# Seven empty turns of the expert loop ahead of the first expert, on TensorE of a gated cross-attention and mixture-of-experts kernel

## The chip, the core and the metric

The kernel runs on one core of a Trainium2 chip. The metric is device time in microseconds (us), from three runs: 1955.55, 1956.10 and 1956.96, median 1956.1.
## What is computed

Two layers over 4096 tokens of width 512. First cross-attention with 16 heads over 128 context rows, then a mixture of 16 experts, two per token, with a capacity of 640 tokens per expert. In short:

```python
x = x + tanh(g_xattn) * attention(layernorm(x), ctx, ctx)
logits = layernorm(x) @ router_w.T + router_b
vals, idx = top_k(logits, 2);  gates = softmax(vals)
pos   = position of the token in its expert's list           # running count over tokens
kept  = pos < 640
packed[e] = the tokens of expert e, padded with zeros to 640
h   = gelu(packed[e] @ w1[e] + b1[e])                        # 512 -> 2048
out = h @ w2[e] + b2[e]                                      # 2048 -> 512
x = x + tanh(g_ffn) * sum over the token's two experts of gate * out
```

## The kernel before

**Two phases.** Phase 1 does attention, the second layer norm and the routing for groups of 512 tokens. It ends with a table in DRAM: for each expert 640 slots, each with a token's number and its gate. Phase 2 is a loop over the 16 experts on every engine. GpSimd writes the last group's table entries (L639), loads the table of expert 0 (L683) and gathers its rows as five tiles of 128 tokens (L689). TensorE turns each tile (L1216, four transposes), ScalarE and VectorE split it into a high and a low part (L894, L1790), and then TensorE multiplies by w1 (L945 to L947, three products for each) and by w2 (L1262 to L1264).

**Arms.** An expert with few tokens needs fewer columns. VectorE counts the steps of 64 tokens for each expert into `n_steps` (L1770), and TensorE has seven copies of the expert's code, the arms, for 4, 5, 6, 7, 8, 9 and 10 steps. The functions `up`, `down_first`, `down` and `last_downs` are written out once for each arm, inside a loop over pairs of hidden blocks. At each turn of the loop over experts (L1356) the sequencer takes a tree of branches in `choose` (L1351, L1353) to the arm that fits, and at the end of the arm it branches to the one place where the loop counts up (L1356) and branches back. The other engines have no arms.

**Order around the change.** After its last product of phase 1 (L1177) TensorE drains and signals `phase1_done` (L1209), waits until VectorE and ScalarE have signalled too (L1210), turns the five tiles of expert 0 (`turn_row`, L1216), each as its gather lands, loads the first number of steps (L1330) and enters the loop. In this trace expert 0 goes through the arm of 6 steps, expert 1 through 7, expert 2 through 9; all seven arms are used by some expert, the arm of 4 only by expert 14. At the end of an expert, `last_downs` mixes the last products by w2 with the turning of the next expert's five tiles; the next expert's first product by w1 waits for four of these tiles to be split (L1232).

Of the kernel before, what the change touches and what calls it, by code (L numbers as in the profile page):

```python
# [44 lines left out]
E = 16  # L45
# [3 lines left out]
ST = CAP // P  # L49
# [10 lines left out]
ARMS = (4, 5, 6, 7, 8, 9, 10)  # L60
# [138 lines left out]
def build(nc, x, ctxT, gx, gf, wqT, bq, wkT, bk, wvT, bv, woT, bo, rwT, rb, w1, b1, w2, b2, out):  # L199
# [4 lines left out]
    with ctx:  # L204
        def sem(name):
            return ctx.enter_context(nc.semaphore(name))
# [11 lines left out]
        n_steps = ctx.enter_context(nc.sbuf_tensor("n_steps", [P, E + 1], I32))  # L218
# [165 lines left out]
        phase1_done = sem("phase1_done")  # L384
# [24 lines left out]
        xg_split = sem("xg_split")  # L409
# [58 lines left out]
        def tiles_of(n, u):  # L468

            if n * STEP > NARROW:  # L470
                starts = [main_start(u) + i * P if i < HALF // P else rest_start(u) + i * P - HALF for i in range(ST)]
                return [(i, min(P, n * STEP - i * P), start, 1) for i, start in enumerate(starts)]
            tiles = -(-n * STEP // P)
            return [(i, min(P, n * STEP - i * P), main_start(u) + i * P, 1 if i < tiles - 1 else 1 + ST - tiles)
                    for i in range(tiles)]
# [464 lines left out]
        def _(pe):  # L940
# [266 lines left out]
            end_logits(G - 1)  # L1207
            end_counts(G - 1)
            pe.drain().then_inc(phase1_done, 1)  # L1209
            pe.wait_ge(phase1_done, 3)  # L1210

            def turn_row(e, i, nothing_halved=False):

                pe.wait_ge(gathered[i], 16 * e + 16)
                for c in range(DC):
                    ins = pe.transpose(psum[:, ROW_BANKS[i], c * P:(c + 1) * P], xg[:, i, c * P:(c + 1) * P],  # L1216
                                       ident[:])
                    if c == 0 and nothing_halved:
                        ins.then_inc(half_added, 1)
                ins.then_inc(xg_turned, 1)  # L1220
# [21 lines left out]
            def half_products(at, k, tile, first):  # L1242

                block = tile[0] - 2
                pe.wait_ge(half_split, at)
                y, both = psum[:, HALF_BANK, :], half_rows[:, k, block, :]
                pe.matmul(y, both, w2_h[:, k, :], start=first, stop=False, skip_group_check=not first)  # L1247
                return pe.matmul(y, both, w2_l[:, k, :], start=False, stop=True, skip_group_check=not first)  # L1248

            def fold_half(e, tile):  # L1250

                i, rows, _, counts_for = tile
                pe.wait_ge(half_copied, e + 1)
                pe.matmul(psum[0:rows, i, :], fold[:], half_sums[:], start=True, stop=True)\
                    .then_inc(odd_rows, counts_for)

            def down_tile(k, tile, first):
                i, rows, start, counts_for = tile
                hh, hl = h_h[:, k, start:start + rows], h_l[:, k, start:start + rows]
                wh, wl = w2_h[:, k, :], w2_l[:, k, :]  # L1260
                y = psum[0:rows, i, :]
                pe.matmul(y, hh, wh, start=first, stop=False, skip_group_check=not first)  # L1262
                pe.matmul(y, hh, wl, start=False, stop=False, skip_group_check=not first)  # L1263
                ins = pe.matmul(y, hl, wh, start=False, stop=True, skip_group_check=not first)  # L1264
                if k == 1:
                    ins.then_inc(odd_rows, counts_for)
                return ins
# [27 lines left out]
            def last_downs(e, n):  # L1295
                pe.wait_ge(h_gelu, e * FU + (UPL + FU - 1))
                turn_row(e + 1, 0)
                pe.wait_ge(h_gelu, e * FU + (UPL + FU))
                tiles = tiles_of(n, 1)
                halved = tiles[-1][1] < P  # L1300
                turn_row(e + 1, 1)
                turn_row(e + 1, 2, nothing_halved=not halved)
                pe.wait_ge(w2_split, e * FU + (UPL + FU))
                pe.wait_ge(h_split, e * FU + (UPL + FU))
                if halved:
                    half_products((e + 1) * FU, 1, tiles[-1], False).then_inc(half_added, 1)
                for tile in tiles[:-2]:
                    down_tile(1, tile, False)
                if len(tiles) == 2:
                    down_tile(1, tiles[0], False)  # L1310
                pe.wait_ge(xg_split, (e + 1) * ST + 1)
                turn_row(e + 1, 3)
                if len(tiles) > 2:
                    down_tile(1, tiles[-2], False)
                pe.wait_ge(xg_split, (e + 1) * ST + 2)
                turn_row(e + 1, 4)
                if halved:
                    fold_half(e, tiles[-1])
                else:
                    if tiles[-1][0] == HALF_BANK:  # L1320
                        pe.wait_ge(half_copied, e + 1)
                    down_tile(1, tiles[-1], False)

            for i in range(ST):
                if i > 2:
                    pe.wait_ge(xg_split, i - 2)
                turn_row(0, i)

            steps_reg = pe.alloc_register("steps_of_next")
            pe.reg_load(steps_reg, n_steps[0:1, 0:1])  # L1330

            def expert(e, n):
                first = e * FU
                with pe.Fori(e * FU, (e + 1) * FU, UPL) as at:
                    up(e, at, 0, n)
                    with pe.If(at > first):
                        down(at, 1, n)
                    up(e, at, 1, n)
                    with pe.If(at == first):
                        down_first(e, n)  # L1340
                    with pe.Else():
                        down(at, 0, n)
                pe.reg_load(steps_reg, n_steps[0:1, bass.ds(e + 1, 1)])
                last_downs(e, n)

            def choose(e, found, arms):
                if len(arms) == 1:
                    expert(e, arms[0])
                    return
                half = len(arms) // 2  # L1350
                with pe.If(found <= arms[half - 1]):  # L1351
                    choose(e, found, arms[:half])
                with pe.Else():  # L1353
                    choose(e, found, arms[half:])

            with pe.Fori(0, E) as e:  # L1356
                choose(e, pe.snap(steps_reg), ARMS)

        @block.vector  # L1360
# [541 lines left out]
```

## Time and profile before

| what | value |
|---|---|
| median of three runs | 1956.1 us |
| the profiled execution's own time | 1956.03 us |
| its span, first to last instruction | 1954.3 us |
| PE busy | 1837.4 us (94%) |
| DVE, ACT, POOL busy | 1225.2, 1135.1, 489.0 us |
| phase 2 on TensorE | from 515.4 us to the end |

TensorE is busy for nearly all of phase 2, so what matters there is when it is not. The view of waits names what ended an idle stretch of an engine; "issue" stands for time in which it waited for nothing that the profile shows, such as its own sequencer. The chain of waits follows the work that ended last. Transfers of instructions have DMA queues of their own in the profile; queue q8 moves blocks of 16 KB (20 packets, 0.33 MB).

### The profile page before, as it was taken

How to read it: one execution, taken by the hardware profiler on the slowest of the kernel's cores; microseconds unless marked ns; L12 is line 12 of the kernel's file. 1: busy time of each engine (PE TensorE's matmuls, PEld its weight loads, DVE VectorE, ACT ScalarE, POOL GpSimd, SP SyncE). 2: the span in 40 equal slices, each digit the busy share in tenths (PEclk: the TensorE clock that was granted, in tenths of full speed). 3: DMA queues.
4: the chain of work that ended last, by engine and by line, in shares of the span. 5: the costliest groups of instructions: out<-in, count | busy, mean ns of one | idle time of the engine just before them, and what ended most of it. 6: DMA issues, size and time to landing. Idle time of an engine off the chain costs nothing.

```text
span 1954.3 us, 31185 instructions
## 1 busy us (share of the span) xinstructions
PE 1837.4 (94%) x9682; PEld 1557.1 (80%) x9683; DVE 1225.2 (63%) x3245; ACT 1135.1 (58%) x2439; POOL 489.0 (25%) x351
## 2 busy tenths in 40 slices
PE   7899999996499999999999999999999999999996
PEld 5677777774397889889988988888888888998895
DVE  8678888875366644774485468565656556448643
ACT  5777777772265544764475467665555555448543
POOL 2434445554403030321033021211303031103301
PEclk9999999997599999999999999999999999999998
DMA  6022222113335242553165244543525253426512
GB/s 232 28 81 87 86 86 75 65 61 128 99 129 146 108 124 86 145 162 113 64 188 149 81 112 162 166 137 133 148 93 160 86 151 102 123 86 187 149 61 27
DMA packets 84087, 225.06 MB, mean 115 GB/s; under 512 B 12674, under 2 KB 13314, under 8 KB 84051
## 3 DMA queue, kind: packets, MB, share of 16 engines
q1 hardware_dynamic: 63138, 181.18, 26.5%
q0 software_dynamic: 20912, 43.42, 10.7%
q8 instruction: 20, 0.33, 0.1%
q14 instruction: 17, 0.13, 0.0%
HBM read 184.04 MB, written 40.52 MB: 115 GB/s over the span
## 4 chain that ended last, share of the span: by engine, by line
PE 82%; DVE 9%; issue 4%; ACT 2%; POOL 1%; DMA 1%; DVEq 0%; SPq 0%; POOLq 0%; ACTq 0%
PE banks L945 14%; PE banks L947 14%; PE banks L946 14%; PE banks L1262 10%; PE banks L1263 10%; PE banks L1264 10%; PE banks L1216 2%; PE banks L1010 2%; PE banks L1247 1%; PE banks L1248 1%; ACT prob L753 1%; PE banks L1022 1%; DVE stats L1396 1%; DVE nmax L1459 1%; DVE y_w L1825 1%
## 5 line engine op out<-in xcount | busy, mean ns | idle before, releaser
L1799 DVE TENSOR_TENSOR h_l<-h_f,h_h 128x768 fp32r<-128x768 f32 (+2 forms) x272 | 247.1, 911 | 549.5 <-ACT h_h L901 548.8
L900 ACT ACTIVATE h_f<-banks,b_cur 128x768 f32<-128x768 f32 (+2 forms) x272 | 235.4, 866 | 459.4 <-PE banks L947 459.1
L945 PE MATMUL banks<-xT_h,w_h 128*128 128x384 f32 (+4 forms) x1344 | 445.2, 331 | 7.9 <-issue 6.5
L947 PE MATMUL banks<-xT_h,w_l 128*128 128x384 f32 (+4 forms) x1344 | 444.0, 330 | 0.0
L946 PE MATMUL banks<-xT_l,w_h 128*128 128x384 f32 (+4 forms) x1344 | 443.4, 330 | 0.0
L709 POOL DMA_INDIRECT out_rows<-y_w,tab_cur x80 | 142.0, 1775 | 976.7 <-DVE y_w L1825 962.1
L1262 PE MATMUL banks<-w_h,h_h 128*128 128x512 f32 x896 | 354.9, 396 | 7.2 <-DVE h_l L1799 6.9
L1263 PE MATMUL banks<-w_l,h_h 128*128 128x512 f32 x896 | 351.1, 392 | 0.0
L1264 PE MATMUL banks<-w_h,h_l 128*128 128x512 f32 x896 | 349.8, 390 | 0.0
L945 PEld LDWEIGHTS banks<-xT_h,w_h 128*128 128x128 f32 x1344 | 254.8, 190 | 34.5 <-DVE xT_l L1790 7.9
L946 PEld LDWEIGHTS banks<-xT_l,w_h 128*128 128x128 f32 x1344 | 254.7, 190 | 16.8
L947 PEld LDWEIGHTS banks<-xT_h,w_l 128*128 128x128 f32 x1344 | 254.9, 190 | 10.5
L890 ACT ACTIVATE w_h<-raw_w 128x512 fp32r<-128x512 f32 x258 | 162.9, 631 | 130.5 <-PE banks L1264 96.7
L901 ACT ACTIVATE h_h<-banks,b_cur 128x768 fp32r<-128x768 f32 (+2 forms) x272 | 233.2, 858 | 0.0
L753 ACT ACTIVATE prob<-banks,nmax 128x128 f32<-128x128 f32 x512 | 179.8, 379 | 46.0 <-DVE nmax L1459 45.5
L1262 PEld LDWEIGHTS banks<-w_h,h_h 128*128 128x128 f32 x896 | 168.6, 188 | 39.0 <-DVE h_l L1799 8.4
L1264 PEld LDWEIGHTS banks<-w_h,h_l 128*128 128x128 f32 x896 | 168.4, 188 | 36.6
L1263 PEld LDWEIGHTS banks<-w_l,h_h 128*128 128x128 f32 x896 | 168.9, 188 | 27.7
L1784 DVE TENSOR_TENSOR w_l<-raw_w,w_h 128x512 fp32r<-128x512 f32 x258 | 176.6, 685 | 8.9 <-ACT w_h L890 8.3
L645 POOL TENSOR_TENSOR prob<-prob,rinv 128x1024 f32<-128x1024 f32 x64 | 121.3, 1896 | 240.2 <-DVE rinv L1467 240.2
L1778 DVE TENSOR_TENSOR w_l<-raw_w,w_h 128x512 fp32r<-128x512 f32 x258 | 176.2, 683 | 0.2 <-ACT w_h L878 0.2
L878 ACT ACTIVATE w_h<-raw_w 128x512 fp32r<-128x512 f32 x258 | 162.7, 631 | 8.4 <-DVEq L1772 8.4
(207 smaller groups left out, 2614.2 us busy)
## 6 DMA issues: line engine op xcount, KB each, us to landing
raw_w<-in_w SPq DMA_DIRECT2D x258, 512.0 KB, 4.1
out_rows<-x SPq DMA_DIRECT2D x33, 256.0 KB, 3.0
xr<-in_x SPq DMA_DIRECT2D x8, 1024.0 KB, 8.1
x_sb<-in_x SPq DMA_DIRECT2D x7, 1024.0 KB, 6.1
xn_rows<-xn SPq DMA_DIRECT2D x28, 256.0 KB, 2.2
b_sb<-in_b SPq DMA_DIRECT2D x16, 256.0 KB, 10.5
xg<-xn_rows,tab_next POOLq DMA_INDIRECT x85, 3.9
xn_rows<-x SPq DMA_DIRECT2D x5, 256.0 KB, 3.3
```

The lines of the kernel that those rows point to most:

```text
L753: ins = act.activation(prob[:, j % 2, h, :], psum[:, 2 * (j % 2) + bank, (h % HQ) * KEYS:(h % HQ + 1) * KEYS], ACT.Exp, bias=nmax[:, j % 2 ...
L900: act.activation(h_f[:, u % 2, cols], h_filling(u)[:, cols], ACT.Gelu, bias=bias)
L901: return act.activation(h_h[:, u % 2, cols], h_filling(u)[:, cols], ACT.Gelu, bias=bias)
L945: pe.matmul(dst, ah, bh, start=(i == 0), stop=False)
L946: pe.matmul(dst, ah, bl, start=False, stop=False)
L947: ins = pe.matmul(dst, al, bh, start=False, stop=(i == n - 1))
L1262: pe.matmul(y, hh, wh, start=first, stop=False, skip_group_check=not first)
L1263: pe.matmul(y, hh, wl, start=False, stop=False, skip_group_check=not first)
L1264: ins = pe.matmul(y, hl, wh, start=False, stop=True, skip_group_check=not first)
L1778: dve.tensor_tensor(w1_l[:, n], raw1[:, r, n * D:(n + 1) * D].rearrange("p (c n) -> p c n", c=DC), f32(w1_h[:, n]), ALU.subtract).then_inc ...
L1784: dve.tensor_tensor(w2_l[:, n], raw2[:, r, n * D:(n + 1) * D], f32(w2_h[:, n]), ALU.subtract).then_inc(w2_split, 1)
L1799: return dve.tensor_tensor(h_l[:, u % 2, cols], h_f[:, u % 2, cols], f32(h_h[:, u % 2, cols]), ALU.subtract)
```

## The change

TensorE's part of phase 2 alone changes. The loop gets 7 + 16 turns. In turns 0 to 6 the register with the number of steps runs from 4 to 10, so each turn takes another arm's path through `choose`; a new branch at the head of the arm (`arm`) jumps over the expert's code to a register move at the arm's end, and the turn goes to the loop's count. The wait for `phase1_done`, the load of the first number of steps and the turning of expert 0's tiles move into the loop, where they run at turn 7 behind another new branch (`first_turns`). The number of the expert gets a register of its own, which each real turn counts up. No product, transfer or wait of the other engines changes.

```diff
             pe.drain().then_inc(phase1_done, 1)
-            pe.wait_ge(phase1_done, 3)
...
-            for i in range(ST):
-                if i > 2:
-                    pe.wait_ge(xg_split, i - 2)
-                turn_row(0, i)
-
             steps_reg = pe.alloc_register("steps_of_next")
-            pe.reg_load(steps_reg, n_steps[0:1, 0:1])
-
-            def expert(e, n):
+            expert_reg = pe.alloc_register("expert_now")
+
+            def first_turns():
+                pe.wait_ge(phase1_done, 3)
+                pe.reg_load(steps_reg, n_steps[0:1, 0:1])
+                for i in range(ST):
+                    if i > 2:
+                        pe.wait_ge(xg_split, i - 2)
+                    turn_row(0, i)
+
+            def expert(n):
+                e = pe.snap(expert_reg, min_val=0, max_val=E - 1)
                 first = e * FU
...
                 last_downs(e, n)
-
-            def choose(e, found, arms):
+                pe.reg_add(expert_reg, expert_reg, 1)
+
+            def arm(turn, n):
+
+                with pe.If(turn >= len(ARMS)):
+                    expert(n)
+                with pe.Else():
+                    pe.reg_mov(steps_reg, min(n + 1, ARMS[-1]))
+
+            def choose(turn, found, arms):
                 if len(arms) == 1:
-                    expert(e, arms[0])
+                    arm(turn, arms[0])
                     return
...
-            with pe.Fori(0, E) as e:
-                choose(e, pe.snap(steps_reg), ARMS)
+            pe.reg_mov(steps_reg, ARMS[0])
+            pe.reg_mov(expert_reg, 0)
+            with pe.Fori(0, len(ARMS) + E) as turn:
+                with pe.If(turn == len(ARMS)):
+                    first_turns()
+                choose(turn, pe.snap(steps_reg), ARMS)
```

The next rows are TensorE's instructions in the program before, from the last products of phase 1 to the first product of the first arm (TENSOR_LOAD loads a register, ISA and REGISTER_ALU compute registers; moves and pure waits are not listed).

```order
L1176 MATMUL banks<-chosen,strict_upper 128x64
L1177 MATMUL banks<-chosen,ones 128x64
L1216 MATMUL banks<-ident,xg 128x128 x20
L1330 TENSOR_LOAD n_steps
L1356 UNCONDITIONAL_BRANCH
L1356 ISA
L1351 COMPARE_AND_BRANCH x2
L1334 ISA
```

The same place in the changed program, whose line numbers differ by up to 13:

```order
L1176 MATMUL banks<-chosen,strict_upper 128x64
L1177 MATMUL banks<-chosen,ones 128x64
L1369 UNCONDITIONAL_BRANCH
L1370 COMPARE_AND_BRANCH
L1328 TENSOR_LOAD n_steps
L1215 MATMUL banks<-ident,xg 128x128 x20
L1370 UNCONDITIONAL_BRANCH
L1362 COMPARE_AND_BRANCH x2
L1352 COMPARE_AND_BRANCH
L1335 ISA
```

The load of the number of steps and the twenty transposes now stand inside the loop, behind the branch of L1370, and each arm has the branch of L1352 at its head.

The end of the last arm and of the loop, before:

```order
L1264 MATMUL banks<-w_h,h_l 128x512
L1353 UNCONDITIONAL_BRANCH
L1356 REGISTER_ALU
L1356 COMPARE_AND_BRANCH
L204 UNCONDITIONAL_BRANCH
```

And in the changed program:

```order
L1263 MATMUL banks<-w_h,h_l 128x512
L1348 REGISTER_ALU
L1352 UNCONDITIONAL_BRANCH
L1354 UNCONDITIONAL_BRANCH
L1369 REGISTER_ALU
L1369 COMPARE_AND_BRANCH
L204 UNCONDITIONAL_BRANCH
```

Each arm now ends with the count of the expert (L1348) and its branch out (L1352); the empty turns arrive behind it, at a move that is not listed and the branch of L1354.

## Rows read from the trace of the kernel before

**Rows 1.** Page: the span, and the queue that loads TensorE's instructions.
```profile
span 1954.3 us, 31185 instructions
...
q8 instruction: 20, 0.33, 0.1%
```

**Rows 2.** Waits of PE: us in total, times, longest us.
```profile
PE banks L1216 <- DMA xg<-xn_rows,tab_next: 27.8, 3, 27.2
...
PE banks L945 <- issue: 6.5, 2, 3.4
```

**Rows 3.** Chain of waits, expert 0's tiles: start us, us, what.
```profile
518.26 1.13 PE banks L1216 x4
...
519.41 0.60 ACT xT_h L894
...
520.04 0.70 DVE xT_l L1790
520.74 1.07 PE banks L1216 x4
...
522.65 0.68 PE banks L945
```

**Rows 4.** Chain of waits, from expert 0 to expert 1.
```profile
596.74 2.74 issue
...
599.94 0.20 PE banks L946
...
600.79 0.37 PE banks L946
```

**Rows 5.** Chain of waits, from expert 1 to expert 2.
```profile
683.97 2.77 issue
```

**Rows 6.** Branches by line: ns min/median/max, first and last start us.
```profile
L1353 PEldq COMPARE_BRANCH  x4: 169/169/3763, 594.2 to 1649.1; - x4
L1351 PEldq COMPARE_BRANCH  x55: 69/201/3577, 521.5 to 1820.8; - x55
L1336 PEldq COMPARE_BRANCH  x128: 77/77/2537, 522.7 to 1916.9; - x128
```

**Rows 7.** Instruction fetches in 594:600, 600:612, 680:690, 786:800: packets, MB, share.
```profile
q8 instruction: 2, 0.03, 2.8%
...
q8 instruction: 1, 0.02, 0.5%
...
q8 instruction: 3, 0.05, 2.6%
...
q8 instruction: 2, 0.03, 0.9%
```

**Rows 8.** Branches of L1356 and L1351 in 598:600.
```profile
L1356 PEldq COMPARE_BRANCH  x1: 244/244/244, 598.1 to 598.1; - x1
...
L1351 PEldq COMPARE_BRANCH  x3: 69/69/227, 598.5 to 599.0; - x3
```

**Rows 9.** Drain L1209 and register load L1330.
```profile
L1209 PEldq DRAIN  x1: 1157/1157/1157, 487.2 to 487.2; - x1
...
L1330 PEldq TENSOR_LOAD <-n_steps x1: 492/492/492, 520.7 to 520.7; - x1
```

**Rows 10.** Stretches: busy by engine, PEclk, DMA share, GB/s.
```profile
522.00:528.00 6.00, 5.35 (x17) 5.35 (x18) 0.69 (x1) 3.04 (x5) 2.23 (x3) 0.50 0.12 21
...
600.00:603.00 3.00, 3.00 (x10) 2.69 (x9) 0.62 (x2) 0.00 (x0) 2.49 (x2) 0.52 0.84 113
```

**Rows 11.** Sequencer's last step (L1232), first product; experts 4 and 15.
```profile
L1232 PEldq FUSED_REGOPS  x1: 37/37/37, 861.3 to 861.3; - x1
...
861.63 0.44 PE L945 MATMUL banks<-xT_h,w_h 128*128 128x384 f32 x1
...
L1232 PEldq FUSED_REGOPS  x1: 37/37/37, 1821.3 to 1821.3; - x1
...
1821.44 0.43 PE L945 MATMUL banks<-xT_h,w_h 128*128 128x384 f32 x1 [0.51 <-DVE xT_l L1790]
```

More of the change, by code:

```diff
@@ L1351, in choose @@
                 with pe.If(found <= arms[half - 1]):
-                    choose(e, found, arms[:half])
+                    choose(turn, found, arms[:half])
                 with pe.Else():
-                    choose(e, found, arms[half:])
-            with pe.Fori(0, E) as e:
-                choose(e, pe.snap(steps_reg), ARMS)
+                    choose(turn, found, arms[half:])
+            pe.reg_mov(steps_reg, ARMS[0])
[4 more added lines that the diff above has]
+                choose(turn, pe.snap(steps_reg), ARMS)
         @block.vector
```

## The prediction

> **What bounds the kernel now.** I read the page first, then TensorE's waits, then the chain of waits around the ends of experts, and last the sequencer's own instructions and the instruction queue. The span is 1954.3 us [rows 1]; the profiled execution took 1956.03, 1.7 more, and the median is 1956.1, so a difference on the path of this trace is taken straight from the median. TensorE is the bound from 522.65 on, and the waits name two stretches in which it does not work and no other engine is to blame. The first is 27.2 us for the first gathered tile of expert 0 [rows 2]: GpSimd is writing the slot table and then gathering, and TensorE's sequencer stands still from the end of its drain, 487.2 + 1.16 = 488.3 [rows 9], to 515.4. The second is "issue", 6.5 us in two pieces [rows 2]. In the chain they are 2.74 us ahead of expert 1 and 2.77 us ahead of expert 2 [rows 4, 5], counted from the moment when the operands were ready.
>
> Their cause is seen on the sequencer. The branch out of an arm takes 169 or 201 ns at the median, but 3763 ns at 594.2 and 3577 ns at 681.3 (the maxima of L1353 and L1351) [rows 6]. In the same stretches queue q8 moves 16 KB blocks of instructions: 2 in 594 to 600, 3 in 680 to 690 [rows 7]. After 800 us it moves none. So the first ends of an arm wait for code, and from expert 3 on all the code of the loop, seven arms, is there. A third long branch, 2537 ns at 522.7 [rows 6], costs nothing: the first products of expert 0 were already handed over and ran meanwhile.
>
> **The change, part by part.**
>
> 1. *The two stalls go.* If the empty turns bring the loop's code in, the branches at 594.2 and 681.3 take 0.2 us. The next expert's first product then starts when its operands are ready: minus 2.74 and minus 2.77 [rows 4, 5]. What is late next is the sequencer itself: at 594.2 + 0.2 + the 1.4 us of steps that stood behind the long branch, + 0.6 of new steps (part 3) it reaches the product at 596.4, before 596.74; at the second place at 683.65, before 683.97. I take minus 5.4.
>
> 2. *A dip of the clock goes.* Right behind the first stall the granted clock is 0.52 in 600 to 603 [rows 10], and a product of 448 columns takes 0.37 us instead of 0.20 [rows 4]. Ten products start in these 3 us [rows 10], each 0.17 late: 1.7 us are lost. Elsewhere idle stretches of TensorE of up to 1.7 us are followed by no such dip; one of 2.35 us at 1770 is, and the second stall is not. With 0.7 us idle in place of 3.4 I take the dip as gone: minus 1.7, between 0 and minus 3.4 (the dip at 1770 may go or come).
>
> 3. *Each real turn gets more branches.* The branch on turn 7 is passed by jumping over the tile turning: a taken branch is 227 to 244 ns, with its gap 0.28 to 0.30; the branch at the arm's head is not taken: 69 ns, with its gap 0.13 (three of L1351 start between 598.5 and 599.0) [rows 8]. One more move and the count of the expert are 0.09 each. Together 0.59 us on the sequencer at each end of an expert. It is hidden where the sequencer is that far ahead. The time from its last step (L1232) to the first product is 0.25 us at experts 4 and 6, 0.51, 0.68 and 0.55 at 8, 9 and 10, 0.06, 0.10 and 0.06 at 11, 12 and 13, and 0.06 at 15 (the first and the last of these nine are shown) [rows 11], and over 1.5 us at 3, 5, 7 and 14. So 0.34 twice, 0.08, 0, 0.04, and 0.53, 0.49, 0.53, 0.53 stay: plus 2.9. TensorE is the bound afterwards, so none of it is given back. The lower bound is 1.6, if the new steps take 0.35.
>
> 4. *The empty turns themselves.* An empty turn is: count 0.09, branch back 0.30, move 0.09, branch on turn 7 taken 0.28, move 0.09, two or three branches of the tree at 0.13 or 0.27, the arm's head taken 0.28, move 0.09, branch out 0.23. That is 1.45 plus 0.26 to 0.81, in all 14.3 us for seven turns. With 0.3 ahead and 0.9 for turn 7's branch, wait and register load (492 ns [rows 9]) the first transposes are free to go at 488.3 + 15.5 = 503.8. There is room for 11.6 us of waiting for code before 515.4 is missed.
>
> How much waiting? The long branches of L1353 and L1351 go to the same place, the loop's count. The second had to wait again 87 us after the first, though only two more blocks had been fetched: the second one in 594 to 600 and the one in 600 to 612 [rows 7]. And two more come in 786 to 800. So a block that a far branch brings can be displaced by the next one in sequence, until everything has found its place. Of the ten blocks fetched in phase 2 (two of them at 522.7 to 526) I read three as the loop's count, three as the block behind it and four as arms. The empty turns go through these same four new blocks one after another, in the order 4, 6, 7, 8 (the arms of 4 and 5 lie in one), and each would displace the loop's count once: four waits, each 3.4 to 3.6 us as measured above the normal branch, and up to 4.0 where the fetch of the next block is in the way. That is 14 to 16 us, 2.4 to 4.4 more than there is room for. The bounds are one wait (no delay) and seven (25 us, 13 us late).
>
> So the first tile starts at about 519.0 instead of 515.4. By then all five tiles have landed, so they go faster: one tile is 1.13 on PE, 0.60 on ACT, 0.70 on DVE, then the fourth tile 1.07, 0.60, 0.70 [rows 3], 4.95 with the gaps, and the first product comes at 524.0 instead of 522.65: plus 1.3. The clock is at half, 0.50 in 522 to 528 [rows 10]; if it rises as much later as the work starts later, another 0.5 to 1.1 us is lost. I take plus 2.1 for expert 0, between minus 0.35 (the register load of 0.49 us is off the path, new branches on it) and plus 3.6, and plus 13 at the far end.
>
> The sum: minus 5.4, minus 1.7, plus 2.9, plus 2.1 is minus 2.1: 1954.0 us. About 0.2% (3.9 us) is what a measurement of this kernel can tell from no change, and this lies within it.
>
> The Trainium skill, "Runtime: NRT & Kernel Launch", section "Instruction fetch mechanics", says that a taken branch to code outside two resident pages makes the engine fetch it first, and that there is no cache beyond these pages. By that rule each later expert would stall again and the empty turns would bring nothing. This trace does not agree: q8 moves nothing after 800 us, over twelve more arms. The part on the stall itself agrees, with 3.6 us.
>
> **The rivals.**
>
> *A. The turns fit into the wait.* At most three waits for code, 10.2 to 11.9 us, and expert 0 starts as before. For: the next block in sequence is asked for early, and the turns take the arms in order. Against: the repeated wait for the same place. Minus 5.4, minus 1.7, plus 2.9, minus 0.35: 1951.5.
>
> *B. The added branches cost less.* If they overlap with waits, 1.0 in place of 2.9, at either start of expert 0: about 1951.5 too, between 1949.7 and 1952.5. Against: at experts 11 to 13 and 15 nothing waits behind the sequencer's last step but the product.
>
> *C. Slower: the empty turns overrun.* A wait for code in each of the seven: 488.3 + 15.5 + 7 x 3.7 = 529.7, first tile 14.3 us late, first product 12 us late. 1956.1 - 7.1 + 2.9 + 13 = 1965. It decides from six waits on, where 22 us are more than the room by 10. For: each empty turn makes two far jumps. Against: from 800 on there is no fetch at all, so the loop's code does fit.
>
> *D. It does not do what it says.* Code that is fetched is displaced again by the time of experts 0 and 1, the two stalls stay, and the branches and a late start are added: 1956.1 + 2.9 + 2.1 = 1961. For it speaks that fetched code went once; against, that it settled for good after two arms. It is also where the page's rule above would lead.
>
> **How the numbers follow.** The forecast 0.42, A 0.25, B 0.13, C 0.10, D 0.10. Around each lies about 2 us. The forecast's own range is 1951.5 to 1957. Leaving 2 in 10 out, most of it above, the range is 1949.8 to 1960. Faster than 1952.2: a tenth of the forecast, six tenths of A, three quarters of B: 0.29. Slower than 1960: nearly all of C, most of D, a little of the forecast: 0.19. Within: 0.52.
>
> **What would show it right or wrong.** Of the stalls: the maxima of the branches out of the arms (new lines 1352 and 1354) at real turns, 0.2 us instead of 3.6, and no "issue" of 2.7 us ahead of experts 1 and 2. Of the fetches: q8 with 22 packets instead of 20, all of phase 2's before 520. Of the empty turns: four branches over 3 us between 488 and 519, and the first L1215 at 519 (515.4 would be A, 529 C). Of the added steps: new gaps of 0.5 us on TensorE ahead of experts 11, 12, 13 and 15. Of the clock: nothing at half behind expert 1's start. A long branch at a real turn would refute part 1; a first tile at 515.4 would refute my count of the waits.

## The result: 0.3% slower, and the profile after

The changed kernel takes 1962.0 us (median of 14 runs, 1957.6 to 1964.9) against 1956.1 for the kernel before (14 runs, 1954.6 to 1958.9). The ratio is 1.0025, with a 95% interval of 1.0017 to 1.0033. The forecast was 1954.0, within 1949.8 to 1960: it missed by 8 us and the time lies outside the range. The profiled execution took 1962.22, its span is 1960.5, 6.2 more than before [rows 1].

First two rows of the page after the change, which answer to [rows 1].

```profile
span 1960.5 us, 31329 instructions
...
q8 instruction: 22, 0.36, 0.1%
```

Then the waits of TensorE (us in total, times, longest us), which answer to [rows 2].

```profile
PE banks L1215 <- issue: 41.4, 1, 41.4
...
PE banks L945 <- issue: 1.7, 4, 0.6
```

The two idle stretches ahead of experts 1 and 2 (6.5 us of "issue" before) have shrunk to four small ones, 1.7 us together. The wait for the first gathered tile has grown from 27.2 to 41.4 us, and it has changed its name: it is no longer put down to the gather but to "issue", the sequencer itself. The queue of instruction blocks has moved 22 packets instead of 20.

Next the sequencer's own instructions between the end of phase 1 and expert 0: the drain, and the four long branches out of an empty turn (L1354).

```profile
L1209 PEldq DRAIN  x1: 1162/1162/1162, 486.4 to 486.4; - x1
...
L1354 PEldq COMPARE_BRANCH  x1: 5996/5996/5996, 489.2 to 489.2; - x1
...
L1354 PEldq COMPARE_BRANCH  x1: 8179/8179/8179, 499.4 to 499.4; - x1
...
L1354 PEldq COMPARE_BRANCH  x1: 6237/6237/6237, 509.6 to 509.6; - x1
...
L1354 PEldq COMPARE_BRANCH  x1: 5516/5516/5516, 518.0 to 518.0; - x1
```

Exactly four branches wait for code, in the turns through the arms of 4, 6, 7 and 8 steps; the last one, at 525.5, is back at 176 ns. But they take 6.0, 8.2, 6.2 and 5.5 us, 25.9 together; the forecast had 14 to 16.

The chain of waits (start us, us, what) through the first tiles of expert 0 starts at GpSimd: the last scatter into the slot table, the table's load and the first gather. In the kernel before:

```profile
505.68 2.11 DMA slot_table<-last_entry,last_dest
...
508.46 2.50 DMA tab_next<-slot_table
...
511.82 1.01 POOL xg L689
```

The same chain in the changed kernel, on to the first product, which answers to [rows 3]:

```profile
504.86 3.54 DMA slot_table<-last_entry,last_dest
...
509.08 3.87 DMA tab_next<-slot_table
...
513.82 3.44 DMA xg<-xn_rows,tab_next
517.26 11.65 issue
528.91 3.66 PE banks L1215 x16
...
533.22 0.70 DVE xT_l L1805
...
533.97 0.69 PE banks L945
```

The scatter and the load take 1.4 us longer each than before, in a window in which code is fetched. So the first gather is issued at 513.8 instead of 511.8 and lands at 517.3, while before the first tile was being turned at 515.5 (the landing at 518.2 in the chain of before, ahead of [rows 3], is that of the third gather). Then nothing happens for 11.65 us, until TensorE's sequencer comes out of the empty turns. The first product of expert 0 starts at 533.97 instead of 522.65, 11.3 us late.

The same chain where the two stalls of [rows 4] and [rows 5] stood, from expert 0 to 1, from expert 1 to 2, and ahead of expert 15:

```profile
606.85 0.30 issue
607.16 0.46 PE banks L945
607.62 0.20 PE banks L946
...
688.77 1.00 PE banks L1253 x2
689.77 0.04 issue
689.82 0.43 PE banks L945
690.25 0.18 PE banks L946
...
1827.47 0.44 issue
1827.91 0.43 PE banks L945
```

Ahead of expert 1 there are 0.30 us of issue in place of 2.74, ahead of expert 2 there are 0.04 in place of 2.77, and the products behind the first one take 0.20 and not 0.37. Ahead of expert 15 a wait of 0.44 is new.

From these starts the whole difference can be put together. Expert 0's first product is 11.32 us later (533.97 against 522.65). From there to expert 1's it takes 73.19 instead of 76.83 us, minus 3.64; from expert 1's to expert 2's 82.66 instead of 87.26, minus 4.60; to expert 3's nothing changes. From expert 3's (801.22, before 798.13) to expert 15's (1827.91, before 1821.44) it is plus 3.38, and to the end minus 0.27. The sum is plus 6.2.

### The profile page after: what moved, and what is told of

Read it like the earlier page. It is cut to its first block, busy times and chain, and to the rows that moved or that the text cites. A ratio compares the mean times of both kernels' runs of the same rounds, so it can differ in the third digit from the quotient of the medians.

```text
span 1960.5 us, 31329 instructions
## 1 busy us (share of the span) xinstructions
PE 1834.8 (94%) x9682; PEld 1555.1 (79%) x9683; DVE 1225.7 (63%) x3245; ACT 1135.0 (58%) x2439; POOL 491.1 (25%) x351
## 4 chain that ended last, share of the span: by engine, by line
PE 82%; DVE 9%; issue 5%; ACT 2%; POOL 1%; DMA 1%; DVEq 0%; SPq 0%; POOLq 0%; ACTq 0%
PE banks L945 14%; PE banks L947 14%; PE banks L946 14%; PE banks L1261 10%; PE banks L1262 10%; PE banks L1263 10%; PE banks L1215 2%; PE banks L1010 2%; PE banks L1247 1%; PE banks L1246 1%; ACT prob L753 1%; PE banks L1022 1%; DVE stats L1411 1%; DVE nmax L1474 1%; POOL slot_table L639 1%
```

## Experiments

Two things are asked. Why does a wait for code cost 6.5 us in an empty turn, when it costs 3.6 to 3.8 at the ends of experts 0 and 1? And what would the idea give without that price? One warning goes ahead: the end of phase 1 moves by itself, so single times are a weak witness. The drain begins between 482.4 and 488.6 us in the profiles of the kernels that share this phase 1 whole; so where a step is in question I compare intervals between marks, and take medians only for verdicts. One such interval is that from the drain's start to the end of the span: 1467.1 us in the kernel before, and 1474.1 in the changed one (1474.6 in a second profile of it).

### No empty turns, branches kept

```diff
-            with pe.Fori(0, len(ARMS) + E) as turn:
+            with pe.Fori(len(ARMS), len(ARMS) + E) as turn:
```

> The changed kernel without its seven empty turns: the loop starts at turn 7; the branch on turn 7, the branch at each arm's head and the expert's own count stay. Theory (the price lies in the empty turns): expert 0's first tile is back at 515.4, the two branches of 3.6 us at the ends of experts 0 and 1 are back, and only the added branches are left over the kernel before, 3.4 us as the changed trace shows between the first products of experts 3 and 15: about 1959.5. Rival (the added branches cost nothing and the trace's differences are chance): 1956.

Measured: 1960.4 us (12 runs), ratio 1.0014 (1.0003 to 1.0025). In its chain of waits both stalls are back:

```profile
596.67 3.10 issue
599.77 0.74 PE banks L945
600.51 0.37 PE banks L946
...
685.01 3.00 issue
688.00 0.68 PE banks L945
688.69 0.32 PE banks L946
```

So it is the empty turns that take the stalls away, and the added branches alone cost time. Products at half the clock (0.37 and 0.32 us) follow both stalls here, and only the first one in the kernel before [rows 4, 5].

### One empty turn, through the arm of 4 steps

```diff
-            with pe.Fori(0, len(ARMS) + E) as turn:
+            with pe.Fori(len(ARMS) - 1, len(ARMS) + E) as turn:
```

> The changed kernel with one empty turn, through the arm of 4 steps. It fetches the loop's count once, by one wait of about 6 us that ends near 495. Theory (a block brought by a far branch is displaced when the next block in sequence comes): although the loop's count has been fetched, the branch out of expert 0's arm waits 3.6 us again, and that of expert 1 too; two issue stalls of 2.7 us in the chain; about 22 instruction blocks; 1959 to 1960. Rival (code that was fetched stays): the branch at the end of expert 0 is short, one stall left at most, 1956.5.

Measured: 1953.9 us in one run, below both expectations; its drain begins 4.3 us earlier than in the kernel before, and from there to the end it takes 1469.1 us, 2.0 more than the kernel before. There is one wait for code, of 6.7 us, and TensorE then waits for the gather again, 28.3 us; but the two stalls stay. The branch out of the empty turn:

```profile
L1354 PEldq COMPARE_BRANCH  x1: 6711/6711/6711, 485.8 to 485.8; - x1
```

TensorE's waits:

```profile
PE banks L1215 <- DMA xg<-xn_rows,tab_next: 29.2, 4, 28.3
...
PE banks L945 <- issue: 9.0, 6, 3.7
```

And the chain ahead of expert 1:

```profile
591.75 2.94 issue
594.68 0.46 PE banks L945
595.15 0.20 PE banks L946
```

The two long branches out of an expert's arm (L1352, 3463 ns at 589.3 and 3448 ns at 675.1) lead to the loop's count, the very code that the branch of the empty turn had waited for and reached at 492.5. So code that was fetched once can be missing again, as the prediction's part 4 had it. Behind this stall of 2.9 us the clock does not fall (0.20), but it does behind the next one, of 3.3 us (0.32), while in the kernel before it fell behind the first of 2.7 only: the stall alone does not decide whether the dip comes.

### One empty turn, through the arm of 10 steps

```diff
-            pe.reg_mov(steps_reg, ARMS[0])
+            pe.reg_mov(steps_reg, ARMS[-1])
             pe.reg_mov(expert_reg, 0)
-            with pe.Fori(0, len(ARMS) + E) as turn:
+            with pe.Fori(len(ARMS) - 1, len(ARMS) + E) as turn:
```

> The changed kernel with one empty turn, through the arm of 10 steps. Theory (each far branch to missing code lays it behind the block fetched last; on the way to the last arm the code comes in its natural order, each block followed by the next): this one turn brings all the code, in two waits at far branches and two for a block asked for just before, 12 to 20 us in all, so it ends before 510; first tile at 515.4; no long branch at any real turn; no block fetched after 515. 1956.1 - 5.5 - 1.7 + 3.4 - 0.3 = 1952. Rival 1 (each arm must be entered once itself): the stalls at the ends of experts 0 and 1 stay, 1959. Rival 2 (waits at this place cost 6 to 8 us whatever the order, four of them): 24 to 32 us, first tile late by up to 5: 1955.

> One empty turn through the arm of 10 steps, all branches of the changed kernel kept: the same kernel as the one timed at 1950.5 us (ratio 0.9964), for a comparison on one chip with the one that has fewer branches. Theory: 1950 to 1951, ratio 0.9965 to 0.9975, as before. Rival (the first figure was a draw of phase 1's varying end, which moved by 4 us between runs): 1953 to 1954, since from the drain to the end it took 0.8 us longer than the kernel before, and the gain then lay in phase 1 alone.

Measured: 1950.5 us (6 runs), ratio 0.9964 (0.9950 to 0.9978); and on another chip 1953.1 (12 runs), ratio 0.9984 (0.9975 to 0.9994). By the medians it is faster both times, and the stalls are gone. But the second figure is that of the rival: 1953 to 1954, if the first was a draw of phase 1's moving end. The intervals say the same: from the drain's start to the end of the span the two profiles take 1467.9 and 1468.1 us, 0.8 and 1.0 more than the kernel before. So that this variant gains anything behind phase 1 is not shown. The waits for code in the profile of the first, on the tree of branches (L1362) and at the arm's head (L1352):

```profile
L1362 PEldq COMPARE_BRANCH  x2: 5013/6360/7707, 484.5 to 492.3; - x2
...
L1362 PEldq COMPARE_BRANCH  x2: 5013/5478/5943, 492.3 to 497.4; - x2
...
L1352 PEldq COMPARE_BRANCH  x1: 4532/4532/4532, 503.5 to 503.5; - x1
```

The first two rows share the branch at 492.3. So it is again four waits, 7.7, 5.0, 5.9 and 4.5 us, 23.2 together, more than the 12 to 20 of the expectation. But six turns of some 2 us are saved, and the sequencer is through at about 508, before the first tile has landed. One turn through the last arm fetches the code on the way to it, and that is enough for experts 0 and 1 to end without a wait for code. It does not bring in everything: queue q8 moves six more blocks between 515 and 800 us, where the expectation had none, but no branch out of an arm is longer than 0.3 us. What it does cost is seen on GpSimd's side, in the chain ahead of the first tile (before, the table's last scatter took 2.11 and its load 2.50 us):

```profile
502.39 5.30 DMA slot_table<-last_entry,last_dest
...
508.37 4.22 DMA tab_next<-slot_table
```

### Seven empty turns in descending order

```diff
-                    pe.reg_mov(steps_reg, min(n + 1, ARMS[-1]))
+                    pe.reg_mov(steps_reg, max(n - 1, ARMS[0]))
...
-            pe.reg_mov(steps_reg, ARMS[0])
+            pe.reg_mov(steps_reg, ARMS[-1])
```

> The changed kernel with the same seven empty turns in the other order, arms of 10, 9, 8, 7, 6, 5, 4. Same number of instructions. Theory (the order decides how often the loop's count is displaced): waits only in the first turn, as in the run with one turn, the other six take 2.1 us each; the turns end at 488 + 16 + 12 to 20 = 516 to 524, against 527 in the changed kernel, expert 0 starts 0 to 8 us late instead of 11; 1952 to 1959, and less than the changed kernel by 3 at least. Rival (four waits whatever the order): 1962 as the changed kernel.

Measured: 1971.8 us (12 runs, in two heaps, 1953 to 1958 and 1971 to 1976), ratio 1.0047 (1.0020 to 1.0074). The profiled one is of the upper heap: eight long branches, 3.0 to 6.5 us each, and TensorE waits 53.3 us for its first tile:

```profile
PE banks L1215 <- issue: 53.3, 1, 53.3
```

My theory of the order fell here: by the places of the long branches, a block that the far jump to the arm of 10 had displaced was fetched again in the second turn. Which block is put in the place of which I could not settle, nor what divides the two heaps.

### The weights held back during the empty turns

```diff
+            sp.wait_ge(xg_split, 1)
             with sp.Fori(0, E - 1) as e:
```

> The changed kernel, but SyncE waits for the first split tile of expert 0 before it enters its own loop over experts, so the transfers of the fifth pair of w1 and w2 and of b2, which the changed kernel starts at 498.4 to 499.4 us, beside its second long wait for code, now start after the empty turns. Theory (other transfers on the same DMA engines set the price of a wait for code): the second long branch, 8.2 us in the changed kernel, falls to 5.5 to 6.5; the other three, which lie beside the table's scatters and other fetches, stay at 5.5 to 6.2; sum 22.5 to 24.5 instead of 25.9, first product by w1 about 2 us earlier after the drain, time about 1960. Rival (the engine's own fetches, several blocks for each far branch, one behind the other, set the price, whatever else moves): the four stay at 6.0, 8.2, 6.2 and 5.5, sum 25 to 27, time 1962. Four long branches under both.

> The changed kernel once more, for a second profile of the empty turns. Theory (the sum of the four waits belongs to the kernel, the share of each to the draw): long branches of 4.5 to 8.5 us each in another division, sum 24.5 to 27, first tile at 39 to 42 us after the end of phase 1's drain. Rival (the sum itself varies as much as between the changed kernel and the one whose weights were held back, 25.9 against 24.3): a sum below 24.5, and then holding the weights back has shown nothing.

Measured: 1958.5 us (10 runs), ratio 1.0008 (0.9999 to 1.0017). The second wait fell, further than the 5.5 us expected (the line number is one higher here):

```profile
L1355 PEldq COMPARE_BRANCH  x1: 5219/5219/5219, 500.4 to 500.4; - x1
```

It is 5.2 instead of 8.2 us, and the DMA engines' share in 498 to 508 us is 0.06 instead of 0.55. But the first wait, which lies ahead of these weights, came out at 7.7 instead of 6.0, so the sum fell to 24.3 only. The changed kernel's second profile tells how to read that: 7.7, 8.1, 4.9 and 5.7 us, sum 26.5, in 1958.7 us. The wait beside the weights is 8.1 to 8.2 in both profiles and 5.2 without them; the others vary by more than 1 us from run to run, and the sum of the unchanged kernel hardly does. So by these three profiles the weights cost the second wait 3 us, and the sum 1.6 to 2.2.

### The DMA engines emptied

```diff
+            sp.wait_ge(turned, 1)
             with sp.Fori(0, E - 1) as e:
...
-                    if 1 <= j < 1 + TPG and w.has(3):
+                    if 1 <= j < 1 + TPG and w.has(3) and not (isinstance(g, int) and g - 3 >= G - 2):
...
-            for t in range(TPG):
-                scatter(G - 1, t, last_dest, last_entry)
-            pool.wait_ge(scattered, G * (16 * 2 * TPG))
+            pool.wait_ge(scattered, (G - 2) * (16 * 2 * TPG))
             pool.wait_ge(phase1_done, 3)
+            pool.wait_ge(turned, 1)
...
             def first_turns():
+                pe.sem_inc(turned, 1)
```

> The changed kernel with the DMA engines emptied beside the empty turns: the scatters of the last two groups' table entries are left out (so some tokens' experts are missing from the output), and the load of the table, the gathers of expert 0 and the fifth pair of weights wait until TensorE's turn 7. Theory (contention with the table's scatters and the weights sets the price of a wait for code): the four long branches take 3.4 to 4.2 us each as at the ends of experts 0 and 1 in the kernel before, sum 14 to 16.5 us, and turn 7 comes 31 us after the end of the drain, instead of 40. Rival (the price is of the fetches themselves, since a far branch inside the empty turns finds the fetch of the next block in sequence ahead of it): 5.5 to 8 us each, sum 23 to 27, turn 7 at 39 to 41 us after the drain. In between (18 to 22) both have a share. The total time says nothing, as the gathers are held back.

Measured: 1968.9 us, which says nothing: the kernel leaves out the scatters of the last two groups' table entries, so some tokens are missing from its output, and it holds the gathers back. The four branches out, in four stretches:

```profile
L1357 PEldq COMPARE_BRANCH  x1: 5026/5026/5026, 491.9 to 491.9; - x1
...
L1357 PEldq COMPARE_BRANCH  x1: 4652/4652/4652, 501.1 to 501.1; - x1
...
L1357 PEldq COMPARE_BRANCH  x1: 4920/4920/4920, 507.8 to 507.8; - x1
...
L1357 PEldq COMPARE_BRANCH  x1: 4531/4531/4531, 514.9 to 514.9; - x1
```

And the queue of instruction blocks (packets, MB, share) beside the second of them, 501.1 to 505.8:

```profile
q8 instruction: 2, 0.03, 4.0%
```

The sum is 19.1 us, in between, where both theories have a share. Of the 25.9 us in the changed kernel 6.8 are contention with the table's scatters, its load, the gathers and the weights. The remaining 19.1 are still 4.8 a piece, and the row of the queue says what may be in it: two blocks were moved during one wait. At 594.2 in the kernel before it was one.

### The branch out made later

The rest was tried twice. In each empty turn something was put between the branch at the arm's head and the branch out, on top of the kernel with the emptied engines.

```diff
                 with pe.Else():
+                    for _ in range(5):
+                        pe.reg_load(idle_reg, iota_i[0:1, 0:1])
                     pe.reg_mov(steps_reg, min(n + 1, ARMS[-1]))
```

> The kernel with the emptied DMA engines (table entries of the last two groups missing from the output), and in each empty turn five register loads, about 2 us, between the branch at the arm's head and the branch out. There the four waits took 4.5 to 5.0 us, against 3.6 to 3.8 at the ends of experts 0 and 1 in the kernel before. Theory (an empty turn leaves the arm 0.5 us after it has jumped into it, while the block behind the arm is still being fetched, and the fetch of the loop's count waits for that one): with 2 us more in the arm the fetch behind it is over, and each of the waits falls to 3.4 to 3.9 us, sum 14 to 15.5. Rival (a wait for code is dearer here for another reason, such as the clock or the jump's distance): 4.5 to 5.0 again, sum 18 to 20. The time itself says nothing.

Measured: waits of 4.8, 4.8, 4.8 and 4.8 us, sum 19.2. It looked as if the theory fell, but the trace holds no such loads, whose result was not used. So the run is a second profile of the kernel with the emptied engines, and shows how steady its price is. The second attempt made the next turn's number depend on the loads (they read a zero):

```diff
                 with pe.Else():
                     pe.reg_mov(steps_reg, min(n + 1, ARMS[-1]))
+                    for _ in range(4):
+                        pe.reg_load(idle_reg, ident[0:1, 1:2].bitcast(I32))
+                        pe.reg_add(steps_reg, steps_reg, idle_reg)
```

> The kernel with the emptied DMA engines again (table entries of the last two groups missing from the output), now with four register loads and four additions that the next number of steps depends on, between the branch at the arm's head and the branch out; the five loads of the attempt before were not in its trace, since their result was not used. Some 1.6 to 2.4 us stand in each empty turn before the branch out. Theory (the branch out waits behind the fetch of the block that follows the arm, asked for when the turn came into the arm): that fetch is over by then, and each of the four waits falls from 4.8 to 3.4 to 4.0 us, sum 14 to 16. Rival (the far branch itself makes two fetches, the needed block second): 4.5 to 5.0 again, sum 18 to 20, with the first of two fetches starting 0.5 us after the branch. A third outcome: the wait moves to the register loads, if they stand in the block that is missing.

Measured (1976.2 us, again without meaning): the branches out now start about 2 us later in their turn, and the long ones are these:

```profile
L1358 PEldq COMPARE_BRANCH  x1: 3339/3339/3339, 492.1 to 492.1; - x1
...
L1358 PEldq COMPARE_BRANCH  x1: 3755/3755/3755, 503.3 to 503.3; - x1
...
L1358 PEldq COMPARE_BRANCH  x1: 3902/3902/3902, 511.0 to 511.0; - x1
...
L1358 PEldq COMPARE_BRANCH  x1: 3502/3502/3502, 518.9 to 518.9; - x1
```

The queue's row beside the second of them, 503.3 to 507.1:

```profile
q8 instruction: 1, 0.02, 2.3%
```

3.3, 3.8, 3.9 and 3.5 us, sum 14.5, and one block in each wait instead of two. The expectation holds and its rival, two fetches of the far branch itself, falls. Which code a block holds is not in the trace, but the counts and times fit one reading: when a turn comes into an arm, the sequencer asks for the block behind the arm; the empty turn leaves the arm 0.5 us later, and its far branch has to wait for that fetch before its own begins, 1.2 us a time. The Trainium skill, "Runtime: NRT & Kernel Launch", section "Instruction fetch mechanics", says that the sequencer drives its own DMA queue to fetch the next page while executing the current one; these two runs agree, with two blocks in a wait that follows at once and one in a wait that follows 2 us later.

### One empty turn with fewer branches, and with the weights held back

```diff
             def arm(turn, n):
-
-                with pe.If(turn >= len(ARMS)):
+                if n != ARMS[-1]:
+                    expert(n)
+                    return
+                with pe.If(turn >= 1):
                     expert(n)
                 with pe.Else():
-                    pe.reg_mov(steps_reg, min(n + 1, ARMS[-1]))
+                    first_turns()
...
-            pe.reg_mov(steps_reg, ARMS[0])
+            pe.reg_mov(steps_reg, ARMS[-1])
             pe.reg_mov(expert_reg, 0)
-            with pe.Fori(0, len(ARMS) + E) as turn:
-                with pe.If(turn == len(ARMS)):
-                    first_turns()
+            with pe.Fori(0, E + 1) as turn:
```

The first way round of the arm of 10 is then the turning of expert 0's tiles, and no other turn passes a new branch but where an expert takes that arm. The variant adds the wait of SyncE shown above.

> One empty turn, through the arm of 10 steps alone, with the added branches reduced: no branch on the turn at the head of the loop, none in the six other arms; the arm of 10 alone asks whether the turn is the first, and its other way turns expert 0's tiles. Theory (the added steps cost what they take on the sequencer, 0.5 us at each end of an expert that has no lead): against the one empty turn with all branches, 1950.5 us, about 2.5 to 3 us less, 1947.5 to 1948.5, and no gaps of 0.5 us ahead of experts 11, 12, 13 and 15. Rival 1 (the added steps cost nothing that counts; what after lost was all ahead of expert 0): as the one turn with all branches, 1950.5. Rival 2 (the layout of the code changes with the arms' heads, and the loop's code is no longer all in after one turn): a long branch of 3.5 us at the end of expert 0 or 1, 1951 to 1955.

> The one empty turn with reduced branches, once more, beside a variant. Theory (8.7 us from the stalls and the dip, 2 us from a clock that rises at the first product of expert 0, less 1 us of branches): 1946 to 1948.5, ratio 0.9945 to 0.996. Rival (part of the 10 us was phase 1's varying end, as for the one turn with all branches, which came out at 1950.5 once and 1953.1 once): 1949 to 1951, ratio 0.9965 to 0.9975.

> The same, and the fifth pair of w1 and w2 and b2 held back by SyncE until the first tile of expert 0 is split. Theory (the fetches of code and the scatters and the table's load share the DMA engines with these weights, and the last scatter took 4.6 us instead of 2.1): without the weights the four waits sum to 20 to 22 us instead of 22.9 and the first tile comes up to 1 us earlier, 1946 to 1947.5; it costs nothing later, as the fifth pair is wanted only at the fifth pair's turn. Rival 1 (the fetches alone delay the table's transfers): no change within 0.5 us. Rival 2 (the weights held back then compete with the gathers or come too late for expert 0's fifth pair): a new wait of TensorE for raw weights in expert 0, 1949 to 1953.

Measured: 1946.9 us (5 runs), ratio 0.9953 (0.9940 to 0.9966); once more, 1950.6 (8 runs), ratio 0.9970 (0.9959 to 0.9981); the variant 1948.4 (6 runs), ratio 0.9960 (0.9947 to 0.9972). All three beat both kernels. The second figure lies in its rival's range, 1949 to 1951: the clock that rose with the first product of expert 0 in the first profile (products of 0.17 us at once) did not in the second, so those 2 us come and go, and the drain began 4.1 us later. From the drain's start to the end the two profiles take 1460.9 and 1460.5 us, 6.2 and 6.6 less than the kernel before, so here the gain lies behind phase 1. The step in question is read in the second profile, from expert 3's first product to expert 15's, on TensorE's rows:

```profile
791.92 0.41 PE L945 MATMUL banks<-xT_h,w_h 128*128 128x320 f32 x1
...
1816.08 0.44 PE L945 MATMUL banks<-xT_h,w_h 128*128 128x384 f32 x1 [0.77 <-DVE xT_l L1806]
```

It is 1024.16 us, against 1023.31 before and 1026.69 in the changed kernel. So of the 3.4 us that the added steps cost 2.5 go with the branches that were taken out, and the "issue" ahead of experts' first products falls from 1.7 to 0.2 us.

With the weights held back the four waits sum to 18.6 us instead of 22.9 and 23.3, and the table's last scatter takes 2.12 us instead of 4.61 and 2.84. The sum is below the 20 to 22 us expected, the time above the 1946 to 1947.5. No wait for weights appears later. Its median lies between the other two, and though its one profile takes 3 us less from the drain on (1457.6), a part of that is a clock that rose 3 us earlier than in the second profile; so that this is worth time is not shown.

## Why the prediction was wrong, point by point

**1. The two stalls go: right.** Forecast minus 5.4. With the dip of point 2 the two intervals from expert 0 to 2 became 8.24 us shorter. The first of them holds the stretch at half clock behind the late start, 4.1 us long instead of 5.8 (the products fall from 0.32 to 0.18 us at 538.1 after and at 528.5 before), which is 0.9 of it. The other 7.4 stand against 7.1 forecast for both points.

**2. The dip goes: right in this profile, but on weak ground.** There is no half clock behind expert 1's start. Yet the same sort of stall was followed by a dip both times in the kernel without empty turns, only behind the first stall in the kernel before, and only behind the second in the one with the turn through the arm of 4. I treated as a consequence what comes and goes by itself, and that it came out here was in part luck.

**3. Each real turn gets more branches: right in its mechanism, 0.5 us short.** Forecast plus 2.9, measured plus 3.4, at the places named: at 11, 12, 13 and 15 the steps between first products grew by 0.54, 0.56, 0.69 and 0.58 against 0.53, 0.49, 0.53 and 0.53. The steps are about 0.1 dearer than 0.59, and the two experts with a lead of 0.25 lost 0.45 and 0.40 instead of 0.34.

**4. The empty turns: the step that failed, by the price of one wait for code.** The count was right, four waits in the turns through the arms of 4, 6, 7 and 8, and two packets more on the queue. Even the path behind it was right: from the first tile to the first product 5.1 us, forecast 4.95. But the sum of the waits was given as 14 to 16 us and was 25.9. I took 3.4 to 4.0 us from two branches at the ends of experts, where nothing else had just been asked for, and carried them to a place with other neighbours. The runs divide the 25.9 us into 14.5 for the waits by themselves, which is the forecast's figure, 4.6 for another block that is fetched first, by the reading above the one behind the arm, and 6.8 for contention. The prediction named the first of these additions ("where the fetch of the next block is in the way") and gave it 0.4 us, where it costs 1.2. It named the second not at all: the whole window lies in the time in which GpSimd's scatters and the weights use the same DMA engines, and the share of their busy time there, 0.34 in 488 to 515 us of the kernel before, could have been read.

A second term was put at nothing: what the fetches do to GpSimd's transfers. The scatter and the load ahead of the gathers took 2.8 us more together, and the first tile's rows landed at 517.3. Even turns that had ended in time would have found the first tile 1.8 us late. For the same reason not all five tiles would have been there at 519.0, as the fifth gather was issued only at 518.9; the overrun hid both.

With 11 us more the sequencer had no room left at all. The first tile came at 528.9 instead of the forecast 519.0, and expert 0 began 11.3 us late instead of 1.3; plus 10.5 with the clock in place of plus 2.1. Together: minus 7.4, plus 3.4, plus 10.5, minus 0.3 is the plus 6.2 of the two spans.

**The rivals.** A is refuted by the fourth wait and the first tile at 528.9, B by plus 3.4 where it had 1.0. C, the overrun, is what happened in its size (first tile at 529.7, first product 12 us late) but not in its mechanism: it wanted seven waits of 3.7 us, and there were four of 6.5. I put its point of decision into the number of waits alone and gave it 0.10; a rival "four waits, each dearer" had the same outcome and was not among them. The sum of the waits should have been the variable, with a range for each factor. D, that it does not do what it says, is refuted: the last of the 22 blocks is fetched before 526 us, and sixteen experts run after it without one. That code can be displaced is shown all the same, by the turn through the arm of 4 alone. The rule of two resident pages (the Trainium skill, "Runtime: NRT & Kernel Launch", section "Instruction fetch mechanics"), which would have led there, is not what this chip did with the code of seven arms.

The forecast of the range failed with it: for the far end of part 4 I had plus 13 on paper, and the range stopped at plus 8.

## What to carry to other kernels

A cost that is read at one place of a trace (here 3.6 us for code that is missing) holds for the neighbours that it had there. Before it is carried to another place, look at what moves on the same DMA engines in that window, and at what the same queue was asked for just before. Work that is to fill a wait must be measured against that wait by its sum and by its worst case; here the one turn that goes through the farthest arm, with the branches of the others left out, does the same warming in about 24 us instead of 40 and is 0.3 to 0.5% faster than the kernel before.

## What the hardware showed that I had not expected

- A branch to code that is missing took 3.3 to 3.9 us with the DMA engines quiet and one block moved meanwhile, 4.5 to 5.0 when it left a block that it had just jumped into (two blocks moved), and 3.8 to 8.2 in the windows of scatters, gathers and weights (3.0 and 3.1 for two of the eight in descending order).
- The fetches mostly hinder in return. In the profiles with fetches in the same window the last scatter into the slot table took 2.8 to 5.3 us, and the load of the 5 KB table 2.5 to 4.5; without fetches there it was 2.1 to 2.6 and 2.5. With the weights held back from the leaner kernel the scatter took 2.1 in spite of the fetches.
- In the changed kernel the code of all seven arms stays once it is in. But code that one empty turn had fetched was missing again at the end of expert 0, and the same seven turns in descending order made eight waits where ascending ones made four.
- An idle stretch of TensorE of 3.1 to 3.8 us ahead of expert 1 or 2 was followed by a fall of the granted clock four times (after 3.4, 3.4, 3.7 and 3.8 us) and not twice (after 3.1 and 3.6), in three nearly equal programs.
